# Second self attention: the split of the output one and two slots sooner in two engines' programs

### Which function is being tuned?

```python
def attention(q_in, kv_in, wq, wk, wv, wo, bo):
    ...
    scores = jnp.einsum('bhnd,bhld->bhnl', q, k) * scale
    probs = jax.nn.softmax(scores, axis=-1)
    out = jnp.einsum('bhnl,bhld->bhnd', probs, v)
    out = out.transpose(0, 2, 1, 3).reshape(b, n, H * HD)
    return out @ wo + bo
...
hidden_states = attention(h, h, attn1_wq, ...) + hidden_states
```

### Which lines change?

ScalarE's `high` stands behind slots 3 and 11 in place of 4 and 12; GpSimd's `low` stands behind the addition of slots 3 and 11 in place of 5 and 13. Nothing else is touched.

```diff
@@ GpSimd @@
-                            if n == 5 and i > 0:
+                            if n == 3 and i > 0:
                                 low(2 * i - 1)
-                            if n == 13:
+                            if n == 11:
                                 low(2 * i)
@@ ScalarE @@
-                        if s == 4 and i > 0:
+                        if s == 3 and i > 0:
                             high(2 * i - 1)
-                        if s == 12:
+                        if s == 11:
                             high(2 * i)
```

### What did one profiled run look like?

How to read it: one execution, slowest core, us unless ns; L and a number is a source line. 1 busy time by engine, 2 the same in 40 slices (tenths; PEclk the granted TensorE clock), 3 DMA queues, 4 the chain that set the end, 5 groups by cost and what they waited for, 6 DMA issues and landing times. The chain is left out here.

```text
span 4254.7 us, 62844 instructions
## 1 busy us (share of the span) xinstructions
PE 3868.8 (91%) x23619; PEld 2388.6 (56%) x23619; DVE 2745.4 (65%) x4515; ACT 2343.3 (55%) x3258; POOL 1854.9 (44%) x1198
## 2 busy tenths in 40 slices
PE   3799999994998997998999999999999969999899
PEld 2533443432557886874555555555555537777787
DVE  6599999943537644436666666666666627665665
ACT  1267777771443333444677767676767744444332
POOL 1288870001203102005777777777777753222200
PEclk9789999996789998999999999999999989999999
DMA  4735334305522006883222221222122110000100
GB/s 160 176 56 78 66 46 53 37 2 99 100 39 57 18 11 221 305 302 123 79 71 90 75 80 70 90 75 80 70 90 75 55 31 10 10 10 1 42 14 17
DMA packets 318000, 328.14 MB, mean 77 GB/s; under 512 B 133420, under 2 KB 236780, under 8 KB 313348
## 3 DMA queue, kind: packets, MB, share of 16 engines
q1 hardware_dynamic: 315044, 315.17, 27.6%
q0 software_dynamic: 2656, 8.97, 0.7%
HBM read 195.47 MB, written 127.55 MB: 76 GB/s over the span
## 5 line engine op out<-in xcount | busy, mean ns | idle before, releaser
L1768 POOL TENSOR_TENSOR f_sums<-f_sums,f_probs 128x1024 f32<-128x1024 f32 x384 | 915.1, 2383 | 123.9 <-ACT f_probs L1888 101.6
L1785 DVE TENSOR_REDUCE f_mx<-f_s 128x1 f32<-128x512 f32 x1024 | 655.7, 682 | 368.4 <-PE f_s L1913 360.7
L1888 ACT ACTIVATE f_probs<-f_st 128x1024 f32<-128x1024 f32 x512 | 520.2, 1016 | 424.1 <-PE f_st L1939 423.9
L1370 DVE TENSOR_REDUCE f_mx<-f_s 128x1 f32<-128x512 f32 x1024 | 638.5, 683 | 50.9 <-PE f_s L1502 28.5
L1482 ACT ACTIVATE f_probs<-f_st 128x512 f32<-128x512 f32 x1024 | 535.8, 601 | 225.6 <-PE f_st L1519 225.5
L1863 ACT ACTIVATE f_st<-f_shift 128x1024 f32<-128x1024 f32 x512 | 526.6, 1029 | 44.5 <-DMA f_shift<-shift 28.3
L1913 PE MATMUL f_s<-f_k,f_q 64*128 64x512 f32 x3072 | 499.3, 415 | 10.7 <-DVE f_mx L1785 10.7
L1955 PE MATMUL f_acc<-f_probs,f_v 128*64 128x512 f32 x2048 | 495.6, 605 | 0.0
L1913 PEld LDWEIGHTS f_s<-f_k,f_q 64*128 64x128 f32 x3072 | 279.8, 185 | 260.8 <-DVE f_mx L1785 140.1
L1939 PE MATMUL f_st<-f_q,f_k 64*128 64x512 f32 x3072 | 409.1, 395 | 4.8 <-ACT f_st L1863 4.8
L1519 PE MATMUL f_st<-f_q,f_k 50*128 50x512 f32 x1024 | 332.5, 472 | 6.9 <-ACT f_probs L1482 6.8
(11 more groups left out here) (317 smaller groups left out, 7724.0 us busy)
## 6 DMA issues: line engine op xcount, KB each, us to landing
q<-f_stage SPq DMA_DIRECT2D x80, 512.0 KB, 2.9
k<-f_stage SPq DMA_DIRECT2D x80, 512.0 KB, 2.9
f_q<-q SPq DMA_DIRECT2D x32, 1024.0 KB, 4.9
f_k<-k SPq DMA_DIRECT2D x32, 1024.0 KB, 7.1
f_shift<-shift SPq DMA_DIRECT2D x32, 1024.0 KB, 4.7
v<-f_v_stage SPq DMA_DIRECT2D x64, 256.0 KB, 3.1
f_v<-v SPq DMA_DIRECT2D x32, 512.0 KB, 3.9
f_q<-q SPq DMA_DIRECT2D x96, 128.0 KB, 4.3
```

The costliest lines, as they stand in the source:

```text
L1370: v.tensor_reduce(mx[:, i % 2, c:c + 1], bank[u % 4][:, :], AX_X, ALU.max).then_inc(s_free, 1)
L1768: g_.tensor_tensor(out, out, probs[:, n % NP, :, :], ALU.add).then_inc(sum_done, 1)
L1785: v.tensor_reduce(mx[:, i % 2, c:c + 1], bank[u % 3][:, :], AX_X, ALU.max).then_inc(s_free, 1)
L1888: a_.activation(probs[:, s % NP, :, :], stb[s % 2][:, :, :], ACT.Exp, scale=L.scale).then_inc(p_ready, 1)
```

### How long did it take before?

| what | before |
|---|---|
| time, median of 3 runs | 4256.58 us |
| time of the profiled execution | 4256.93 us |
| span of the profiled execution | 4254.7 us |
| TensorE busy (matmul) in the span | 3868.8 us, 91% |
| GpSimd busy | 1854.9 us, 44% |
| ScalarE busy | 2343.3 us, 55% |
| 2500 to 3000 us, inside the stage: TensorE, ScalarE, GpSimd, VectorE busy | 478.36, 352.49, 380.76, 332.41 us |
| granted TensorE clock in that stretch | 1.00 |

### Did it help?

The kernel now needs 1.6% less time.

With the change the kernel takes 4184.49 us, the median of 4 runs (4181.15 to 4207.59); before it takes 4257.09 us, the median of 4 (4255.4 to 4263.07). The ratio is 0.9839, with a 95% interval of 0.9802 to 0.9875. The profiled execution took 4186.04 us, with a span of 4183.8 us.

A forecast was written before the change was run, and what follows sets the result against it. The prediction took TensorE to set the stage's pace, busy for 478 of 500 us. Its terms summed as 4256.6 - 61 - 10 = 4185 us, with 4172 to 4212 us in 8 cases of 10.

The forecast's parts named there:

- the two terms of the forecast, 61 and 10: Stage: 61 us from the idle time ahead of the output projection, 10 us from weight loads held up by seeds.
- the unnamed idle time ahead of the projection: TensorE ahead of the output projection: waits called "issue", 67.7 us in 62 halves, claimed to be waiting for GpSimd's subtraction.
- the hole is worth 61 us: TensorE's idling ahead of the output projection goes: 62 x (1.09 - 0.1) = 61 us.
- a remainder of 0.1 us for the projection's second bank: Output projection: about 0.1 us may stay, as its second bank needs a maximum that VectorE takes about then.
- ScalarE's copy fits into a hole with 0.15 us to spare: ScalarE ahead of the exponential: high part done by about 2535.45, exponential at 2535.62, some 0.15 us to spare.
- the way to a slower kernel that the prediction named: ScalarE's exponential and GpSimd's sums come late, costing 0.3 us a half beyond the gain: 4275 us; slower by over 0.2%: 0.03.
- the copy's sooner place gives 10 us: The copy leaves ScalarE's busier slot, where it held up the next seed: 10 of 27.6 us of waiting weight loads.
- the sums end about a microsecond ahead of the denominator: GpSimd's four later additions, 2.45 us each, end at about 2547.4, about a microsecond ahead of the denominator's earlier place.
- the seeds: Weight loads waiting where ScalarE's copy held up the next seed: 10 us counted of 27.6.

### Why was the prediction right, and where its terms were off?

The main cause: ahead of every output projection TensorE stood idle for about 1 us, because GpSimd's subtraction of the low part stood in its program behind the additions of two slots that it doesn't need. The change takes both from in front of the subtraction, and this wait went from 73.6 us in the stage to 2.9 us, all of it ahead of the last projection, whose copy and subtraction stand behind the loop and were not moved. With the subtraction moved by one slot and nothing else, the stage fell from 1502.2 to 1442.3 us (the kernel to 4208.05 us, from 4258.09), so this alone is shown to carry 59.9 of the 68.7 us.

The forecast was 4185 us, and the kernel took 4184.49. That they agree to half a microsecond is luck: the four runs with the change lie between 4181.15 and 4207.59 us. What can be compared is the stage, which lost 68.7 us where the two terms of the forecast, 61 and 10, make 71. Its steps:

- That the unnamed idle time ahead of the projection is a wait for GpSimd: right. Before the change the subtraction ended 0.10 us ahead of the projection's start; with ScalarE's copy moved alone, which leaves the subtraction behind the same additions, the wait stayed and grew to 1.17 us, and the kernel took 4261.4 us, no different from before.
- That the hole is worth 61 us, its 1.09 us less a remainder of 0.1 us for the projection's second bank: about right. The kernel with only the subtraction moved, by one slot, measured the term by itself: 59.9 us. The 1.09 us is a mean of two kinds: of the 62 halves, 60 had a hole of about 1.03 us, and the last two had 2.99 and 2.97 us. In one half of the usual kind the stretch from the scores ahead of the projection to the values behind it shrank from 2544.56 - 2541.09 = 3.47 us to 2513.73 - 2511.19 = 2.54 us. In detail 1.88 - 0.78 = 1.10 us of start-to-start time went, and the projection itself became longer, from 1.59 to 1.76 us. So the net is 0.93 us in this half; if all 62 were like it, 58 us, against 61 forecast. Most of the 0.17 us is the remainder that was forecast: the second bank starts 2512.82 - 2512.66 = 0.16 us behind the first one's last product and runs its second product 0.22 us later, where the products otherwise follow at 0.12, 0.14 us in all. The first of VectorE's two maxima there (2512.07 us, some 0.69 us long) ends just ahead of the second bank's start; no run tests that it is the cause.
- That ScalarE's copy fits into a hole with 0.15 us to spare: right. The exponential behind it still had 0.17 us of idling for TensorE. So the way to a slower kernel that the prediction named, a late exponential and late sums, did not come in the usual halves.
- That the copy's sooner place gives 10 us: it was right in kind and somewhat high. With GpSimd's subtraction one slot sooner in both, the stage was 8.1 us shorter with the copy moved than without. By itself, with the subtraction left where it was, the copy's move gave nothing (stage 1502.1 us): TensorE came sooner to a projection that could not start sooner.
- That the sums end about a microsecond ahead of the denominator: right for the steps that also make scores (0.97 us to spare), and it is the step that failed at the end of the stage. In the last halves no scores are left to make, TensorE arrives sooner, and waits for the sums, 2.46 to 3.99 us at a time. The prediction didn't look at these halves. The loss is small, since the wait took the place of a hole of about 3 us ahead of the projection: from the fifth last projection to the last it was 80.8 us before (3392.26 to 3473.06) and 77.6 us after (3321.63 to 3399.24), 3.2 us less, where four halves of the usual kind gave 4.4.

The rows behind the 3.47 and 2.54 us, before and then after (start us, us, instruction):

```profile
2541.09 0.85 PE L1913 MATMUL f_s<-f_k,f_q 64*128 64x512 f32 x6
...
2544.56 1.94 PE L1955 MATMUL f_acc<-f_probs,f_v 128*64 128x512 f32 x8
```

```profile
2511.19 0.85 PE L1913 MATMUL f_s<-f_k,f_q 64*128 64x512 f32 x6
...
2512.07 1.29 DVE L1785 TENSOR_REDUCE f_mx<-f_s 128x1 f32<-128x512 f32 x2 [0.79 <-PE f_s L1913]
...
2512.66 0.28 PE L1979 MATMUL f_s<-f_w_hi,f_o_lo 128*128 128x256 f32 x1
...
2512.82 0.39 PE L1979 MATMUL f_s<-f_w_hi,f_o_hi 128*128 128x256 f32 x1
...
2513.04 0.28 PE L1979 MATMUL f_s<-f_w_lo,f_o_hi 128*128 128x256 f32 x1
...
2513.73 1.94 PE L1955 MATMUL f_acc<-f_probs,f_v 128*64 128x512 f32 x8
```

The projections and denominators of those last halves, before and then after, show the exchange (start us, us, instruction, idle before):

```profile
3436.77 0.36 PE L1979 MATMUL f_s<-f_w_hi,f_o_hi 128*128 128x256 f32 x1 [2.97 <-issue]
...
3443.45 1.08 PE L1964 MATMUL f_s<-f_sums,f_ones 128*64 128x512 f32 x4
```

```profile
3363.37 0.39 PE L1979 MATMUL f_s<-f_w_hi,f_o_hi 128*128 128x256 f32 x1
...
3370.98 1.08 PE L1964 MATMUL f_s<-f_sums,f_ones 128*64 128x512 f32 x4 [2.46 <-POOL f_sums L1768]
```

The two terms of the forecast, the hole and the seeds, are not the two moves. The hole's term rests on both moves together, since GpSimd subtracts what ScalarE has copied; the runs show how much. The copy moved alone gave nothing. The subtraction moved by two slots without the copy gave nothing either (4257.41 us, stage 1502.3 us): GpSimd idled 1.81 us at the subtraction for the copy, its four later additions came late, and TensorE waited 58.2 us for the denominator's sums in place of 60.8 us for the low part. So each half of the change by itself is worth nothing, and both together 68.7 us in the stage. The copy's move is what makes the subtraction's second slot harmless; one slot would not have needed it, and there the two do add: 59.9 us for the subtraction's one slot and 8.1 for the copy's move on top, 68.0 of the 68.7.

### What carries over to other kernels?

An engine that runs in order has a window for each side task: it must not stand so late that its reader waits, nor so early that it waits for its own input and holds up what comes behind it. Work out both bounds from the timeline, the end of the input and the start of the reader, and move the tasks of one chain together; here the window was one slot with the copy left in place (behind slot 4; 3 was too early and 5 too late), and at least two with it moved (3 and 4). Idle time that the profile can't name is best matched by end times: a task that ends 0.1 us before the idle engine starts, half after half, is the first candidate, and moving that task alone is the test, as was done here.

### What did the runs show that I had not expected?

- A gap between two of GpSimd's additions cost nothing. With 0.15 us of idling between them, before the change, the first of the two and the subtraction behind them started 2541.60 - 2536.72 = 4.88 us apart. With the copy moved alone the two ran back to back, and it was 2513.91 - 2509.03 = 4.88 us again. The two additions of before:

```profile
2536.72 2.37 POOL L1768 TENSOR_TENSOR f_sums<-f_sums,f_probs 128x1024 f32<-128x1024 f32 x1 [0.39 <-ACT f_probs L1888]
...
2539.24 2.40 POOL L1768 TENSOR_TENSOR f_sums<-f_sums,f_probs 128x1024 f32<-128x1024 f32 x1 [0.15 <-ACT f_probs L1888]
```

- The rest of the kernel varies more than the stage. In six profiled executions of the same instructions outside the stage, the stage's first product with the values started between 1965.1 and 1985.4 us, a spread of 20 us, while the two kernels that gained nothing kept the stage within 0.1 us of the 1502.2 before. The granted clock, as the mean over the span, goes with the time: of 19 runs of the kernel before, the two slowest (4271.91 and 4271.6 us) had 0.949 and 0.948, and the fastest (4249.86 us) 0.954. From 2050 to 3350 us, inside the stage, it was 1.00 in all six traces. No run tests whether the clock is the cause, or what moves it. A move of 8 us, as ScalarE's, is read from the stage in the traces and not from the medians.
